# A reordered attention query loop: residual convolution and value projection move between scores and transposes, the query projection between transposes and outputs

## Chip, cores and metric

One core of one Trainium2 chip runs the whole program. The metric is device time in microseconds (us) from the start of the program to its end; smaller is better. A profiled execution leaves a trace with every instruction's start and duration on the five engines: PE (TensorE matmul, with PEld its weight loads), DVE (VectorE), ACT (ScalarE), POOL (GpSimd) and SP (SyncE, which here only issues transfers).

## What is computed

The reference is a block of three residual parts on 32 items of 64 channels by 1024 tokens: a long convolution with a gated linear unit, an attention of the Nystrom kind, and a recurrent layer. The change lies in the attention's query half alone. Per item, with 8 heads of 16 and 32 landmarks:

```python
sim1 = einsum('bhid,bhjd->bhij', q, k_l)      # 1024 tokens x 32 landmarks, 8 heads
a1 = softmax(sim1, axis=-1)
out = a1 @ a2_inv @ (a3 @ v)                  # a2_inv and a3 @ v come from the stage before
res = conv(v, res_w)                          # 33 taps along the tokens, one filter per head
out = (out + res) @ w_out + b_out
return x + out
```

## The kernel before, in words

The program runs its stages one after the other; `attention` (lines 1355 to 1676) is the query half, after `landmarks` and before the recurrent layer's normalization. It works on 32 items, one per **pass** of `batch(bb, h, ...)`; h is 0 or 1, n = 2 bb + h is the item and p = n + 1 the number of the pass. Two items share the 128 partitions of the output, so the outputs of a pair are made once, in the pass with h = 0 that follows the pair. The hardware loops `Fori` of PE (line 1485), ACT (1555) and DVE (1670) hold two passes and run 14 times; the first two and the last two passes are written out.

Each engine runs its own fixed order, written by hand, and semaphores tie the orders together. PSUM is a ring of six banks: the list `USES` (lines 1340 and 1341) names the 18 uses of a pass in PE's order, with the engine that empties each ("v" DVE, "a" ACT). `begin(p, k)` makes PE wait until the use six places earlier is emptied, `filled` waits for PE to have done a use, `emptied` for its evacuation. A use's place in the list so decides which bank it gets and whom PE waits for.

PE in one pass before the change: the product with the pseudo-inverse (`mt`, L1444), the scores (`sim1`, L1453, four banks), the transposes of the **previous** item's softmax weights (`a1t`, L1419, four banks), with h = 0 the outputs of the previous pair (L1432 and L1434, two banks), the product with the output weights (`n2`, L1465), the residual convolution of this item (`res`, L1472 and L1473, two banks), and the query and the value projection of the **next** item (L1406 and L1407, two banks each).

DVE: the masked copy `mtb` (L1631), for each score bank a maximum and a subtraction (L1637, L1638), then for each of the four blocks `softmax1` (a sum L1644 and a reciprocal L1645); between blocks 1 and 2 the output evacuations (L1622, h = 0) and the copy of `n2` (L1653), between blocks 2 and 3 the transpose of `res` into `vc` (L1657), and last `value_blocks`, the transpose of the next item's values into `vb` (L1615).

ACT: `high` (L1547) puts the next item's input into `xs` as f16; then the exponentials (L1521) with the evacuations of the transposes (`weights`, L1517) between them; then `query_out` (L1502) and `value_out` (L1511) for the next item. POOL: `low` (L1575) writes the rest of the f16 split of `xs`; then the landmark operands `avb` and `kb` (L1579, L1568); then it multiplies the four softmax blocks by their reciprocals (L1593), each after DVE's `softmax1` of the block. SP loads two tiles of the residual input (L1389) after each second output evacuation.

`t.q`, `t.v`, `t.vb`, `t.kb` and `t.xs` are single buffers; `t.e1`, the softmax weights, is double over h.

Of the kernel before, what the change touches and what calls it, by code (L numbers as in the profile page):

```python
# [7 lines left out]
F32 = mybir.dt.float32  # L8
# [992 lines left out]
def landmarks(nc, a, ps):  # L1001
# [3 lines left out]
    with ExitStack() as ctx:  # L1005
# [334 lines left out]
USES = [("mt", "v"), ("sim1", "v"), ("sim1", "v"), ("sim1", "v"), ("sim1", "v"), ("a1t", "a"), ("a1t", "a"), ("a1t", "a"), ("a1t", "a"),  # L1340
        ("out", "v"), ("out", "v"), ("n2", "v"), ("res", "v"), ("res", "v"), ("q", "a"), ("q", "a"), ("v", "a"), ("v", "a")]
# [14 lines left out]
def attention(nc, a, ps, res_d):  # L1356
# [3 lines left out]
    with ExitStack() as ctx:  # L1360
        t = alloc(nc, ctx, "at", dict(
            xs=([P, L], F16), q=([P, L], F32), v=([P, L + Q], F32), vc=([P, 2, L], F32), vb=([P, Q, L // Q + 1], F32),
# [18 lines left out]
        AHEAD = {"p": use("q"), "a": 4, "v": PER["v"]}  # L1381

        with nc.Block() as block:
# [8 lines left out]
            def _(pe):  # L1392
# [17 lines left out]
                def transposes(p, n, h):  # L1410

                    for u in range(4):
                        o = begin(p, use("a1t", u))
                        pe.wait_ge(s.a1, 4 * n + u + 1)
                        for hh in range(2):
                            for j in range(2):
                                c = 256 * hh + P * j
                                src = t.e1[:, h, u, H * j + HH * hh:H * j + HH * hh + HH, :].rearrange("p h m -> p (h m)")
                                mm = pe.matmul(o[:, c:c + P], src, a.ident[:, :], start=True, stop=True, is_transpose=True)  # L1419
                        mm.then_inc(s.ps, 3 if h == 0 and u == 3 else 1)  # L1420

                def outputs(p):

                    emptied(pe, p - 1, use("res", 1))
# [12 lines left out]
                def batch(bb, h, first, last):  # L1437
# [11 lines left out]
                    for u in range(4):  # L1449
                        o = begin(p, use("sim1", u))  # L1450
                        for j in range(2):
                            tl = 2 * u + j
                            mm = pe.matmul(o[:, 256 * j:256 * j + 256], t.q[:, P * tl:P * tl + P],  # L1453
                                           t.kb[:, :, :].rearrange("p h m -> p (h m)"), start=True, stop=True)
                        mm.then_inc(s.ps, 7 if first and u == 3 else 1)
                    if first:
                        emptied(pe, p, use("sim1", 3))
                    else:
                        transposes(p, n - 1, 1 - h)
                        if h == 0:  # L1460
                            outputs(p)
# [19 lines left out]
                project(0, "q")  # L1481
                project(0, "v")
                batch(0, 0, True, False)
                batch(0, 1, False, False)
                with pe.Fori(1, HB - 1) as bb:
                    batch(bb, 0, False, False)
                    batch(bb, 1, False, False)
                batch(HB - 1, 0, False, False)
                batch(HB - 1, 1, False, True)
                emptied(pe, B, use("a1t", 3))  # L1490
                emptied(pe, B, use("res", 1))
                transposes(B + 1, B - 1, 1)
                outputs(B + 1)

            @block.scalar
            def _(act):
                def query_out(p):

                    for e in range(2):
                        k = use("q", e)  # L1500
                        filled(act, p, k)
                        act.activation(t.q[:, BK * e:BK * e + BK], bank[k % NRING], ACT.Identity, scale=1.0 / SC,  # L1502
                                       bias=a.bqkv[:, 0:1]).then_inc(s.aa, 1)

                def value_out(p):
                    for e in range(2):
                        k = use("v", e)
                        filled(act, p, k)
                        if e == 0 and (not isinstance(p, int) or p):
                            act.wait_ge(s.vbl, p)  # L1510
                        act.activation(t.v[:, Q // 2 + BK * e:Q // 2 + BK * e + BK], bank[k % NRING], ACT.Identity, scale=1.0 / SC,  # L1511
                                       bias=a.bqkv[:, 2:3]).then_inc(s.aa, 5 if e == 1 and isinstance(p, int) and p == 0 else 1)
# [10 lines left out]
                def batch(bb, h, first, last):  # L1523
# [24 lines left out]

                act.sem_inc(s.aa, AHEAD["a"])
                high(0, 0, 0)  # L1550
                query_out(0)
                value_out(0)
                batch(0, 0, True, False)
                batch(0, 1, False, False)
                with act.Fori(1, HB - 1) as bb:
                    batch(bb, 0, False, False)
                    batch(bb, 1, False, False)
                batch(HB - 1, 0, False, False)
                batch(HB - 1, 1, False, True)
# [50 lines left out]
            def _(dve):  # L1610
# [14 lines left out]
                def batch(bb, h, first, last):  # L1625
# [7 lines left out]
                    for u in range(4):  # L1633
# [5 lines left out]
                                          ALU.subtract).then_inc(s.av, 3 if u == 3 and (first or h == 1) else 1)  # L1639
# [8 lines left out]
                    softmax1(1)  # L1648
                    if h == 0 and not first:
# [18 lines left out]
                batch(0, 0, True, False)  # L1668
                batch(0, 1, False, False)
                with dve.Fori(1, HB - 1) as bb:  # L1670
                    batch(bb, 0, False, False)
                    batch(bb, 1, False, False)
                batch(HB - 1, 0, False, False)
                batch(HB - 1, 1, False, True)
# [298 lines left out]
```

## Time and profile before

| | us |
|---|---|
| median of 3 runs | 4464.02 (4463.25 to 4472.85) |
| the profiled execution, time | 4459.41 |
| the profiled execution, span of the trace | 4457.9 |
| PE busy in the span (42878 matmul records) | 3666.9, 82% |
| DVE busy | 2419.5, 54% |
| ACT busy | 1851.8, 42% |
| POOL busy | 656.4, 15% |
| convolution and gated unit, and all that comes before attention's query half | 0 to about 3117 |
| `attention`, from its first projection to its last output evacuation | 3117.7 to 3683.1 |
| recurrent layer's normalization and its loop | 3684 to 4458 |

How to read it: busy shares are averages over stages that have different limits, so the question is asked inside the attention stage. A timeline row gives the start, the duration and what ended the idle time before it; matmul ends are modelled and overlap the next start, so the distance between two starts is what a piece of work really occupies on PE. The trace also gives the clock that TensorE was granted, 1.00 being 2.4 GHz and 0.50 being 1.2 GHz. The recurrent loop (line 1848) makes 4096 matmuls, each with a weight load, in its 16 trips.

### The profile page before, as it was taken

The numbers are of one execution on the slowest core, as the hardware profiler recorded it, in microseconds if no ns is written. First come the engines' busy times: TensorE is split into PE (matmuls) and PEld (weight loads), VectorE is DVE, ScalarE is ACT, GpSimd is POOL, SyncE is SP. The second block draws the span as 40 slices with busy tenths as digits, with TensorE's granted clock in tenths as the row PEclk, the third lists the DMA queues.
The fourth block names the chain that finished last, engine by engine and source line by source line (L and its number), as shares of the span: only waits on it lengthen the run. The fifth ranks groups of instructions, "written<-read, shape, count | busy, mean of one in ns | idle before, by whom it ended". The sixth has DMA issues, their size and how long they took to land. (4 is left out here: it accounts for less than half of the span.)

```text
span 4457.9 us, 105195 instructions
## 1 busy us (share of the span) xinstructions
PE 3666.9 (82%) x42878; PEld 1937.3 (43%) x42878; DVE 2419.5 (54%) x3201; ACT 1851.8 (42%) x3379; POOL 656.4 (15%) x845
## 2 busy tenths in 40 slices
PE   0399999999999999999994579999888887555554
PEld 0144444444444444444441268887545553233332
DVE  6356666656666666666543865554777774211211
ACT  0234544444444544444432425444444444333332
POOL 0111111111111111111101212212434430000000
PEclk9799999999999999999996779999999999555555
DMA  6523332323332323333304200000000000000000
GB/s 119 110 69 85 76 72 72 89 70 82 79 75 72 90 70 74 77 76 81 84 10 86 75 2 3 3 3 3 15 14 19 14 14 1 0 19 0 19 19 19
DMA packets 95254, 218.39 MB, mean 49 GB/s; under 512 B 38844, under 2 KB 47172, under 8 KB 94884
## 3 DMA queue, kind: packets, MB, share of 16 engines
q1 hardware_dynamic: 65379, 124.35, 12.0%
q0 software_dynamic: 29504, 88.48, 8.1%
q8 instruction: 308, 5.05, 0.5%
q14 instruction: 63, 0.51, 0.0%
HBM read 49.06 MB, written 25.37 MB: 17 GB/s over the span
## 5 line engine op out<-in xcount | busy, mean ns | idle before, releaser
L450 PE MATMUL ps<-conv_hi,cw_glu_hi 128*128 128x512 f16 x2048 | 779.6, 381 | 4.8 <-DVE conv_lo L681 4.8
L451 PE MATMUL ps<-conv_lo,cw_glu_hi 128*128 128x512 f16 x2048 | 777.5, 380 | 0.0
L452 PE MATMUL ps<-conv_hi,cw_glu_lo 128*128 128x512 f16 x2048 | 777.1, 379 | 0.0
L1854 PE MATMUL ps<-rn_yx,fw_vw 128*32 128x32 f32 x4096 | 331.4, 252 | 298.5 <-ACT rn_yx L1866 296.3
L691 DVE SCALAR_TENSOR_TENSOR conv_th<-ps,cw_bglu,conv_th 128x512 f32<-128x512 f32 x256 | 192.2, 751 | 432.4 <-PE ps L452 431.2
L379 POOL DMA_DIRECT2D conv_zb<-conv_zt x384 | 193.4, 510 | 1488.9 <-PE ps L435 872.6
L1854 PEld LDWEIGHTS ps<-rn_yx,fw_vw 128*32 128x32 f32 x4096 | 193.5, 141 | 436.5 <-ACT rn_yx L1866 434.1
L1866 ACT ACTIVATE rn_yx<-ps 64x32 f32<-64x32 f32 x1024 | 194.6, 190 | 433.7 <-PE ps L1854 433.7
L450 PEld LDWEIGHTS ps<-conv_hi,cw_glu_hi 128*128 128x128 f16 x2048 | 200.2, 98 | 344.6 <-DVE conv_sv L695 62.9
L435 PE MATMUL ps<-conv_zb,cw_toep 64*32 64x64 f32 x8192 | 284.0, 218 | 74.0 <-DMA conv_za<-conv_zt 64.4
L435 PEld LDWEIGHTS ps<-conv_zb,cw_toep 64*32 64x32 f32 x8192 | 243.6, 106 | 183.0 <-issue 183.0
L517 ACT ACTIVATE conv_zs<-ps,cw_benc 128x512 f32<-128x512 f32 x256 | 175.4, 685 | 331.8 <-PE ps L420 331.6
L452 PEld LDWEIGHTS ps<-conv_hi,cw_glu_lo 128*128 128x128 f16 x2048 | 200.6, 98 | 242.6 <-issue 1.4
L451 PEld LDWEIGHTS ps<-conv_lo,cw_glu_hi 128*128 128x128 f16 x2048 | 200.7, 98 | 216.8 <-issue 1.3
L535 ACT ACTIVATE conv_th<-ps,cw_bglu 128x512 f32<-128x512 f32 x256 | 175.4, 685 | 286.5 <-PE ps L452 285.3
L1874 DVE TENSOR_SCALAR rn_yx<-fw_xn 64x512 f32 (+1 forms) x64 | 37.9, 593 | 467.8 <-PE ps L1854 467.3
L524 ACT ACTIVATE conv_zo<-ps 128x512 f32<-128x512 f32 x256 | 152.7, 596 | 329.2 <-PE ps L435 329.2
L435 PE MATMUL ps<-conv_za,cw_toep 64*32 64x64 f32 x8192 | 283.9, 218 | 0.0
L470 PE MATMUL ps<-conv_sv,cw_wc 128*32 128x512 f32 x1536 | 271.0, 605 | 1.0 <-ACT conv_sq L541 1.0
L471 PE MATMUL ps<-conv_sq,cw_wc 128*32 128x512 f32 x512 | 267.6, 605 | 0.0
L671 DVE STREAM_TRANSPOSE conv_zt<-conv_zs 128x1024 f32<-128x1024 f32 x128 | 249.9, 2025 | 29.7 <-ACT conv_zs L517 29.2
L695 DVE SCALAR_TENSOR_TENSOR conv_sv<-ps,cw_bencs,conv_th 128x512 f32<-128x512 f32 x256 | 192.2, 751 | 121.4 <-PE ps L460 115.8
(342 smaller groups left out, 6482.5 us busy)
## 6 DMA issues: line engine op xcount, KB each, us to landing
conv_za<-conv_zt SPq DMA_DIRECT2D x128, 264.0 KB, 4.4
conv_zb<-conv_zt POOLq DMA_DIRECT2D x128, 264.0 KB, 4.8
conv_za<-conv_zt SPq DMA_DIRECT2D x256, 131.9 KB, 5.4
conv_zb<-conv_zt POOLq DMA_DIRECT2D x256, 131.9 KB, 5.5
prep_xall<-in_x_dram SPq DMA_DIRECT2D x8, 1024.0 KB, 29.7
conv_xin<-in_x_dram SPq DMA_DIRECT2D x32, 256.0 KB, 3.4
conv_xo<-in_x_dram POOLq DMA_DIRECT2D x64, 128.0 KB, 2.7
conv_tokens<-conv_xo POOLq DMA_DIRECT2D x64, 128.0 KB, 2.5
```

The source lines that it names most:

```text
L379: eng.dma_start(out[:, lag:], src[:, 0:Q * K1 - lag]).then_inc(landed[b][c], 16)
L435: mm = pe.matmul(TP[o:o + Q, NBLK * ii:NBLK * ii + NBLK], w.toep[C * r:C * r + C, 2 * c + q, ch, :], z[C * r:C * r + C, :, ch, 1:K1], star ...
L450: pe.matmul(o, w.glu_hi[:, k, col], t.hi[:, par, k, tok], start=(k == 0), stop=False)
L451: pe.matmul(o, w.glu_hi[:, k, col], t.lo[:, par, k, tok], start=False, stop=False)
L452: mm = pe.matmul(o, w.glu_lo[:, k, col], t.hi[:, par, k, tok], start=False, stop=(k == CH - 1))
L470: pe.matmul(D[o:o + Q, :], w.wc[:, m, o:o + Q], t.sv[:, n % 2, :], **f)
L471: pe.matmul(D[C + Q:P, :], w.wc[:, m, C + Q:P], t.sq[:, n % 2, :], **f).then_inc(s.dec_ps, 1)
L671: dve.transpose(t.zt[:, b, :, 1:K1].rearrange("p i k -> p k i"), t.zs[:, L * b:L * b + L].rearrange("p (k l) -> p k l", l=Q)).then_inc(s.t ...
L691: link(dve.scalar_tensor_tensor(out=th, in0=G[2 * (n % 2)], scalar=w.bglu[:, m:m + 1], in1=th, op0=ALU.add, op1=ALU.mult))
L695: dve.scalar_tensor_tensor(out=t.sv[:, n % 2, :], in0=RP, scalar=w.bencs[:, m:m + 1], in1=th, op0=ALU.add, op1=ALU.add).then_inc(s.s_ready, 1)
L1854: mm = pe.matmul(ps[k:k + Q, n % 8, 0:B], f.vw[:, k:k + Q], t.yx[:, n, :], start=True, stop=True)
L1866: act.activation(t.yx[0:C, (n + 1) % NCH, :], ps[0:C, n % 8, 0:B], ACT.Sigmoid).then_inc(s.y, 1)
```

## The change

Nothing is computed differently. PE's order in a pass becomes: `mt`, scores, value projection of the next item, residual convolution of this item, transposes of the previous item, query projection of the next item, outputs (h = 0), `n2`. `USES` follows, so the banks and the waits that stand behind them change. DVE runs three `softmax1` blocks, the transpose of `res`, `value_blocks`, the fourth `softmax1`, then the output evacuations and the copy of `n2`. ACT runs three exponentials, `value_out`, the fourth exponential, the four evacuations of the transposes, `query_out`. `high` now waits for the query projection, which is the last reader of `xs`. Because `res` of a new pair is now written into `vc` ahead of the old pair's outputs, `vc` is doubled and takes an index `par` that alternates from pair to pair; so that it is a constant in the code, a loop body holds four passes and the loops run 7 times. POOL's and SP's code stays as it is. In the first pass the value projection comes ahead of the query projection. The amounts in the semaphore steps (`skip`) keep the counters in line with the list.

```diff
-USES = [("mt", "v"), ("sim1", "v"), ("sim1", "v"), ("sim1", "v"), ("sim1", "v"), ("a1t", "a"), ("a1t", "a"), ("a1t", "a"), ("a1t", "a"),
-        ("out", "v"), ("out", "v"), ("n2", "v"), ("res", "v"), ("res", "v"), ("q", "a"), ("q", "a"), ("v", "a"), ("v", "a")]
+USES = [("mt", "v"), ("sim1", "v"), ("sim1", "v"), ("sim1", "v"), ("sim1", "v"), ("v", "a"), ("v", "a"), ("res", "v"), ("res", "v"),
+        ("a1t", "a"), ("a1t", "a"), ("a1t", "a"), ("a1t", "a"), ("q", "a"), ("q", "a"), ("out", "v"), ("out", "v"), ("n2", "v")]
...
-            xs=([P, L], F16), q=([P, L], F32), v=([P, L + Q], F32), vc=([P, 2, L], F32), vb=([P, Q, L // Q + 1], F32),
+            xs=([P, L], F16), q=([P, L], F32), v=([P, L + Q], F32), vc=([P, 2, 2, L], F32), vb=([P, Q, L // Q + 1], F32),
...
-        AHEAD = {"p": use("q"), "a": 4, "v": PER["v"]}
+        AHEAD = {"p": use("v"), "a": 0, "v": PER["v"]}
...
-                            mm = pe.matmul(o[C * g:C * g + C, :], a.wout[:, g, C * g:C * g + C], t.vc[:, g, tok], start=False, stop=True)
+                            mm = pe.matmul(o[C * g:C * g + C, :], a.wout[:, g, C * g:C * g + C], t.vc[:, par, g, tok], start=False, stop=True)
...
                     emptied(pe, n, use("q", 1))
                     for u in range(4):
                         o = begin(p, use("sim1", u))
+                        if u == 2 and h == 0 and not first:
+                            emptied(pe, n, use("a1t", 1))
                         for j in range(2):
                             tl = 2 * u + j
                             mm = pe.matmul(o[:, 256 * j:256 * j + 256], t.q[:, P * tl:P * tl + P],
                                            t.kb[:, :, :].rearrange("p h m -> p (h m)"), start=True, stop=True)
-                        mm.then_inc(s.ps, 7 if first and u == 3 else 1)
-                    if first:
-                        emptied(pe, p, use("sim1", 3))
-                    else:
-                        transposes(p, n - 1, 1 - h)
-                        if h == 0:
-                            outputs(p)
+                        mm.then_inc(s.ps, 3 if last and u == 3 else 1)
+                    if not last:
+                        pe.wait_ge(s.xs, n + 2)
+                        project(p, "v")
+                    pe.wait_ge(s.vbl, n + 1)
+                    for e in range(2):
+                        src = t.vb[:, DH * e:DH * e + DH, :]
+                        o = begin(p, use("res", e)).rearrange("p (i k) -> p i k", i=DH)
+                        pe.matmul(o, a.taps[:, e, 1, :], src[:, :, :-1], start=True, stop=False)
+                        pe.matmul(o, a.taps[:, e, 0, :], src[:, :, 1:], start=False, stop=True).then_inc(s.ps, 5 if first and e == 1 else 1)
+                    if not first:
+                        transposes(p, n - 1, 1 - h, 4 if last else 0)
+                    if not last:
+                        project(p, "q", 2 if first or h == 1 else 0)
+                    if h == 0 and not first:
+                        outputs(p, 1 - par)
                     o = begin(p, use("n2"))
                     emptied(pe, p, use("mt"))
                     for hh in range(2):
                         mm = pe.matmul(o[:, C * hh:C * hh + C], t.mtb[:, HH * hh:HH * hh + HH, :].rearrange("p h m -> p (h m)"),
                                        a.wout[:, h, C * h:C * h + C], start=True, stop=True)
-                    mm.then_inc(s.ps, 1)
-                    pe.wait_ge(s.vbl, n + 1)
-                    for e in range(2):
-                        src = t.vb[:, DH * e:DH * e + DH, :]
-                        o = begin(p, use("res", e)).rearrange("p (i k) -> p i k", i=DH)
-                        pe.matmul(o, a.taps[:, e, 1, :], src[:, :, :-1], start=True, stop=False)
-                        pe.matmul(o, a.taps[:, e, 0, :], src[:, :, 1:], start=False, stop=True).then_inc(s.ps, 10 if last and e == 1 else 1)
-                    if not last:
-                        pe.wait_ge(s.xs, n + 2)
-                        project(p, "q")
-                        project(p, "v")
+                    mm.then_inc(s.ps, 10 if last else 1)
...
+                with pe.Fori(0, HB // 2 - 1) as it:
+                    for e in range(2):
+                        for h in range(2):
+                            batch(it * 2 + (1 + e), h, False, False, 1 - e)
...
-                    exps(p, 0, h)
-                    exps(p, 1, h)
-                    if not first:
-                        weights(p, 0, 1 - h)
-                    exps(p, 2, h)
-                    if not first:
-                        weights(p, 1, 1 - h)
+                    for u in range(3):
+                        exps(p, u, h)
+                    if not last:
+                        value_out(p, 4 if first else 0)
                     exps(p, 3, h)
                     if not first:
-                        weights(p, 2, 1 - h)
-                        weights(p, 3, 1 - h, 4 if last else 0)
+                        for u in range(4):
+                            weights(p, u, 1 - h, 4 if last and u == 3 else 0)
                     if not last:
-                        query_out(p)
-                        value_out(p)
+                        query_out(p, 2 if isinstance(n, int) and n == B - 2 else 0)
...
-                        filled(act, n - 1, use("v", 1))
+                        filled(act, n - 1, use("q", 1))
...
                     softmax1(0)
                     softmax1(1)
+                    softmax1(2)
+                    k = use("res")
+                    filled(dve, p, k + 1)
+                    dve.transpose(t.vc[:, par, h, :].rearrange("p (k l) -> p k l", l=Q), pair(k).rearrange("p (i k) -> p k i", i=Q)).then_inc(s.av, 4 if first or h == 1 else 2)
+                    if not last:
+                        value_blocks(p)
+                    softmax1(3)
                     if h == 0 and not first:
                         outputs(p, bb - 1)
                     k = use("n2")
                     filled(dve, p, k)
-                    dve.tensor_copy(t.n2[:, h, :, :], bank[k % NRING][:, 0:2 * C].rearrange("p (e n) -> p e n", e=2)).then_inc(s.av, 1)
-                    softmax1(2)
-                    k = use("res")
-                    filled(dve, p, k + 1)
-                    dve.transpose(t.vc[:, h, :].rearrange("p (k l) -> p k l", l=Q), pair(k).rearrange("p (i k) -> p k i", i=Q)).then_inc(s.av, 7 if last else 2)
-                    softmax1(3)
-                    if not last:
-                        value_blocks(p)
```

The same loop form stands on ACT and DVE; `value_out`, `query_out`, `transposes` and `project` get a `skip` argument for the counters, and the first and last passes are called with par 0 and 1.

## Rows read from the trace of the kernel before

**Rows 1.** Busy by stretch: PE, PEld, DVE, ACT, POOL, granted clock; stage, then one stretch (PE).

```profile
3118.00:3672.00 554.00, 481.00 (x2135) 281.38 (x2134) 412.12 (x667) 249.40 (x411) 224.42 (x222) 0.97 0.06 15
...
3316.00:3320.00 4.00, 2.97 (x10) 0.65 0.00 0
```

**Rows 2.** Timeline of PE in one pair of passes: start, us, line, idle before.

```profile
3364.96 0.63 PE L1444 MATMUL ps<-aw_zt,at_avb 128*128 x4
...
3373.81 1.94 PE L1432 MATMUL ps<-at_a1t,at_n 128*64 128x512 f32 x8 [1.74 <-ACT at_a1t L1517]
...
3379.11 0.66 PE L1465 MATMUL ps<-aw_wout,at_mtb 128*128 128x64 f32 x4
3379.61 1.08 PE L1472 MATMUL ps<-at_vb,aw_taps 128*128 128x512 f32 x2
...
3383.10 0.38 PE L1406 MATMUL ps<-at_xs,aw_wqkv_hi 128*128 128x512 f16 x1
...
3384.82 0.58 PE L1444 MATMUL ps<-aw_zt,at_avb 128*128 x4
...
3388.78 1.04 PE L1419 MATMUL ps<-aw_ident,at_e 128*128 128x128 f32 x8
...
3391.32 0.65 PE L1419 MATMUL ps<-aw_ident,at_e 128*128 128x128 f32 x4 [0.67 <-DVE at_e L1638]
...
3399.02 0.63 PE L1444 MATMUL ps<-aw_zt,at_avb 128*128 x4
```

**Rows 3.** Timeline of PE: starts of five passes (their first matmuls).

```profile
3121.11 0.90 PE L1444 MATMUL ps<-aw_zt,at_avb 128*128 128x32 f32 x4
...
3153.03 0.63 PE L1444 MATMUL ps<-aw_zt,at_avb 128*128 x4
...
3309.14 0.58 PE L1444 MATMUL ps<-aw_zt,at_avb 128*128 x4
3326.29 0.63 PE L1444 MATMUL ps<-aw_zt,at_avb 128*128 x4
...
3637.36 0.53 PE L1444 MATMUL ps<-aw_zt,at_avb 128*128 128x32 f32 x4
```

**Rows 4.** Timeline of DVE in one pass, and its last row in the stage.

```profile
3388.15 0.40 DVE L1631 TENSOR_TENSOR at_mtb<-ps,aw_headmask 128x256 f32<-128x256 f32 x1
...
3393.82 0.68 DVE L1644 TENSOR_REDUCE at_sm<-at_e 128x16 f32<-128x512 f32 x1
...
3395.53 0.23 DVE L1653 COPY at_n<-ps 128x128 f32<-128x128 f32 x1
...
3397.52 1.25 DVE L1657 STREAM_TRANSPOSE at_vc<-ps 128x1024 f32<-128x1024 f32 x1 [0.89 <-PE ps L1473]
...
3400.34 2.11 DVE L1615 STREAM_TRANSPOSE at_vb<-at_v 128x1056 f32<-128x1056 f32 x1 [0.71 <-ACT at_v L1511]
3402.26 0.44 DVE L1631 TENSOR_TENSOR at_mtb<-ps,aw_headmask 128x256 f32<-128x256 f32 x1
...
3682.35 0.75 DVE L1622 SCALAR_TENSOR_TENSOR aw_x<-ps,aw_bout,at_tin 128x512 f32<-128x512 f32 x1 [1.75 <-PE ps L1434]
```

**Rows 5.** Instructions by line in the stage: busy us, mean ns | idle before, releaser.

```profile
L1593 POOL TENSOR_TENSOR at_e<-at_e,at_sm 128x512 f32<-128x512 f32 x127 | 131.0, 1047 | 293.1 <-DVE at_sm L1645 293.1
...
L1517 ACT ACTIVATE at_a1t<-ps 128x512 f32<-128x512 f32 x124 | 68.9, 581 | 0.0
...
L1575 POOL TENSOR_TENSOR at_xs<-aw_x,at_xs 64x1024 f16<-64x1024 f16 (+1 forms) x31 | 66.0, 2129 | 27.1 <-ACT at_xs L1547 27.1
...
L1502 ACT ACTIVATE at_q<-ps,aw_bqkv 128x512 f32<-128x512 f32 x64 | 40.6, 683 | 175.9 <-PE ps L1407 175.9
```

**Rows 6.** Branches at the ends of PE's loops: duration ns min/median/max.

```profile
L502 PEldq COMPARE_BRANCH  x6: 83/3470/3685, 635.2 to 1983.7; - x6
...
L1485 PEldq COMPARE_BRANCH  x14: 76/208/243, 3184.1 to 3634.4; - x14
...
L1848 PEldq COMPARE_BRANCH  x16: 76/208/208, 3853.3 to 4442.1; - x16
```

More of the change, by code:

```diff
@@ L1408, in project, with transposes @@
                         mm.then_inc(s.ps, 1 + skip * e)
-                def transposes(p, n, h):
+                def transposes(p, n, h, skip=0):
                     for u in range(4):
@@ L1419, in transposes, with outputs @@
                                 mm = pe.matmul(o[:, c:c + P], src, a.ident[:, :], start=True, stop=True, is_transpose=True)
-                        mm.then_inc(s.ps, 3 if h == 0 and u == 3 else 1)
-                def outputs(p):
-                    emptied(pe, p - 1, use("res", 1))
+                        mm.then_inc(s.ps, 1 + skip if u == 3 else 1)
+                def outputs(p, par):
+                    emptied(pe, p - 1, use("n2"))
                     for e in range(2):
@@ L1433, in outputs, with batch @@
                         for g in range(2):
-                            mm = pe.matmul(o[C * g:C * g + C, :], a.wout[:, g, C * g:C * g + C], t.vc[:, g, tok], start=False, stop=True)
+                            mm = pe.matmul(o[C * g:C * g + C, :], a.wout[:, g, C * g:C * g + C], t.vc[:, par, g, tok], start=False, stop=True)
                         mm.then_inc(s.ps, 1)
-                def batch(bb, h, first, last):
+                def batch(bb, h, first, last, par):
                     n = bb * 2 + h
@@ L1466, in batch, with query_out @@
                                        a.wout[:, h, C * h:C * h + C], start=True, stop=True)
-                    mm.then_inc(s.ps, 1)
-                    pe.wait_ge(s.vbl, n + 1)
-                    for e in range(2):
-                        src = t.vb[:, DH * e:DH * e + DH, :]
-                        o = begin(p, use("res", e)).rearrange("p (i k) -> p i k", i=DH)
-                        pe.matmul(o, a.taps[:, e, 1, :], src[:, :, :-1], start=True, stop=False)
-                        pe.matmul(o, a.taps[:, e, 0, :], src[:, :, 1:], start=False, stop=True).then_inc(s.ps, 10 if last and e == 1 else 1)
-                    if not last:
-                        pe.wait_ge(s.xs, n + 2)
-                        project(p, "q")
-                        project(p, "v")
+                    mm.then_inc(s.ps, 10 if last else 1)
                 pe.sem_inc(s.ps, AHEAD["p"])
                 pe.wait_ge(s.xs, 1)
[L1481 to L1489, printed above, removed]
+                project(0, "v", 6)
+                project(0, "q", 3)
+                batch(0, 0, True, False, 0)
+                batch(0, 1, False, False, 0)
+                with pe.Fori(0, HB // 2 - 1) as it:
+                    for e in range(2):
+                        for h in range(2):
+                            batch(it * 2 + (1 + e), h, False, False, 1 - e)
+                batch(HB - 1, 0, False, False, 1)
+                batch(HB - 1, 1, False, True, 1)
                 emptied(pe, B, use("a1t", 3))
-                emptied(pe, B, use("res", 1))
-                transposes(B + 1, B - 1, 1)
-                outputs(B + 1)
+                emptied(pe, B, use("n2"))
+                transposes(B + 1, B - 1, 1, 2)
+                outputs(B + 1, 1)
             @block.scalar
             def _(act):
-                def query_out(p):
+                def query_out(p, skip=0):
                     for e in range(2):
@@ L1502, in query_out, with value_out @@
                         act.activation(t.q[:, BK * e:BK * e + BK], bank[k % NRING], ACT.Identity, scale=1.0 / SC,
[L1503 to L1505 removed]
+                                       bias=a.bqkv[:, 0:1]).then_inc(s.aa, 1 + skip * e)
+                def value_out(p, skip=0):
                     for e in range(2):
@@ L1511, in value_out @@
                         act.activation(t.v[:, Q // 2 + BK * e:Q // 2 + BK * e + BK], bank[k % NRING], ACT.Identity, scale=1.0 / SC,
-                                       bias=a.bqkv[:, 2:3]).then_inc(s.aa, 5 if e == 1 and isinstance(p, int) and p == 0 else 1)
+                                       bias=a.bqkv[:, 2:3]).then_inc(s.aa, 1 + skip * e)
                 def weights(p, u, h, skip=0):
@@ L1521, in exps, with batch @@
                     act.activation(t.e1[:, h, u, :, :], t.e1[:, h, u, :, :], ACT.Exp).then_inc(s.ex1, 1)
-                def batch(bb, h, first, last):
+                def batch(bb, h, first, last, par):
                     n = bb * 2 + h
@@ L1623, in outputs, with batch @@
                                                  in1=t.tin[:, BK * e:BK * e + BK], op0=ALU.add, op1=ALU.add).then_inc(s.av, 1)
-                def batch(bb, h, first, last):
+                def batch(bb, h, first, last, par):
                     n = bb * 2 + h
@@ L1638, in batch @@
                         dve.tensor_tensor(t.e1[:, h, u, :, :], sim, t.mx[:, u, :].unsqueeze(2).to_broadcast([P, 2 * H, LM]),
-                                          ALU.subtract).then_inc(s.av, 3 if u == 3 and (first or h == 1) else 1)
+                                          ALU.subtract).then_inc(s.av, 1)
                     def softmax1(u):
@@ L1652, in batch @@
                     filled(dve, p, k)
-                    dve.tensor_copy(t.n2[:, h, :, :], bank[k % NRING][:, 0:2 * C].rearrange("p (e n) -> p e n", e=2)).then_inc(s.av, 1)
-                    softmax1(2)
-                    k = use("res")
-                    filled(dve, p, k + 1)
-                    dve.transpose(t.vc[:, h, :].rearrange("p (k l) -> p k l", l=Q), pair(k).rearrange("p (i k) -> p k i", i=Q)).then_inc(s.av, 7 if last else 2)
-                    softmax1(3)
-                    if not last:
-                        value_blocks(p)
+                    dve.tensor_copy(t.n2[:, h, :, :], bank[k % NRING][:, 0:2 * C].rearrange("p (e n) -> p e n", e=2)).then_inc(s.av, 8 if last else 1)
                 dve.sem_inc(s.av, AHEAD["v"])
@@ L1667, in _ @@
                 value_blocks(0)
[L1668 to L1674, printed above, removed]
+                batch(0, 0, True, False, 0)
+                batch(0, 1, False, False, 0)
+                with dve.Fori(0, HB // 2 - 1) as it:
+                    for e in range(2):
+                        for h in range(2):
+                            batch(it * 2 + (1 + e), h, False, False, 1 - e)
+                batch(HB - 1, 0, False, False, 1)
+                batch(HB - 1, 1, False, True, 1)
                 outputs(B + 1, HB - 1)
```

18 lines of the change are left out of this document (9 added, 9 removed).

## The prediction, made before the changed kernel ran

> **What bounds the kernel now.** The page shows PE busy 82% of the span, an average over stages, so I asked first for the busy time of the attention stage alone [rows 1]: PE 481 of 554 us, DVE 412, ACT 249, POOL 224. No engine is full, so waits set the time, and the second view is PE's timeline of one pair [rows 2]. A pass with outputs (call it A, h = 0) runs from 3364.96 to 3384.82, 19.86 us; one without (B) to 3399.02, 14.20: a pair is 34.06 us. What PE really does is read as distances between starts: product and scores 3.96 (3384.82 to 3388.78), outputs 5.30 (3373.81 to 3379.11), n2 0.50, residual convolution 3.49, the two projections 1.72. Four transposes take 0.39 (1.04 for eight less 0.65 for four); with something for their drain I count 1.70 per pass. A pass is 11.37, plus 5.30 in A: **28.04 us of PE work per pair, 6.0 of idle**. The idle lies at the transposes and just behind them: 0.67 until DVE has emptied a score bank, 1.74 until ACT has evacuated the transposes [rows 2].
>
> Third, DVE's timeline [rows 4]. A pass costs it 5.67 to the end of the subtractions (3388.15 to 3393.82), 0.855 for each of four softmax steps (two in 3393.82 to 3395.53), 0.23 for the n2 copy, 1.25 for the transpose of res, 1.92 for value_blocks (3400.34 to 3402.26): 12.5, and 1.5 for two output evacuations of 0.75 in A, so 26.5 per pair. DVE stands idle before the transpose of res, waiting for PE, while PE had stood before DVE: the two engines wait on each other by turns. PE has nothing independent to do between scores and transposes; the convolution and the projections, which could fill this, come later in its queue.
>
> **What each edit does.** Work per pass is the same on all engines; only order, banks and loop form change. I lay the new orders out by hand with the pieces above, each start being the later of the engine's freedom and its last input. Times count from PE's start of the pass.
>
> B, entered with DVE at 0.65: product and scores to 3.96; values to 4.83; convolution to 8.32 (its banks are free: DVE has done two score blocks by 3.7); transposes to 10.0, without a wait, because their score banks were emptied by 6.4 and ACT has emptied the value banks by 6.9. DVE ends the subtractions at 6.3, three softmax steps at 8.9, the transpose of res at 10.15. **The query projection now sits behind this**: it needs the banks of res, so PE waits 0.2, projects until 11.1, and n2 ends the pass at 11.6. DVE still has value_blocks, the fourth softmax and the n2 copy: 13.1.
>
> A, starting there: scores need both query evacuations. ACT empties the transposes from 9.05 at about 0.55 each, start to start (0.581 long [rows 5]) to 11.2, then two query halves of 0.68, ready at 12.5: PE waits 0.45. Next comes the wait for xs, formerly at the end of the pass and **now in its middle, with values, convolution, transposes, queries, outputs and n2 queued behind it on PE, and DVE's transposes behind those**. POOL's input split cannot start before its fourth multiply, which hangs on the fourth softmax, now DVE's last step but one: 13.0 in B's time, 1.05 for the multiply, 2.13 for the split [rows 5], so 4.8 in A's; PE is ready at 4.45 and waits about 0.4. Convolution to 9.2, transposes to 10.9; DVE, which started its maxima 1.0 later than in B, ends the transpose of res at 11.2: wait 0.35. Queries to 12.1, outputs to 17.4, n2 to 17.9; DVE evacuates behind the outputs and is ready for B's product at 18.5, 0.6 into B. That closes the cycle.
>
> Sum 17.9 + 11.6 = 29.5; I add 0.3 for hand-overs that this layout rounds away: **29.8 us per pair**, bounded below by PE's 28.04, and above by 31.5 if each of the four waits is about 0.4 longer. POOL (7 us of work a pass) and ACT (8) stay hidden. The loop through xs, values, convolution, both transposes on DVE, fourth softmax and multiply is 12.2 us long, so B's average cannot fall under that either; A's slack covers it. SP is not moved past anything; its loads go out behind the second output evacuation as before and have a pair's time to land.
>
> The doubled vc costs space only. Four passes per body halve 14 branches to 7. A branch takes 0.208 us at the median today [rows 6] on PE's sequencer, and no gap is seen at 3399.02, where the loop turns [rows 2]. Bounds: a gain of 7 x 0.2 = 1.5 to a loss of 7 x 3.47 = 24, the 3.47 being the convolution loop's branch on a much longer body. The nearest row is the recurrent loop: 4096 matmuls and as many weight loads in 16 trips, 512 instructions a body, and 0.208 us. The new attention body has (2135 + 2134) / 32 x 4 = 534 by [rows 1], so I take nothing.
>
> The Trainium skill ("Runtime: NRT & Kernel Launch", section "Instruction fetch mechanics") says that a taken branch whose target is outside the current two-page window forces a fetch of that page before execution goes on, with pages of 256 instructions. By it the doubled body, past 512 with its waits, would pay, and the gain would be the 24 us of the upper bound smaller. By the recurrent loop's rows it does not, and the fourth rival below keeps the case.
>
> **Clock.** Fourteen pairs from 3153.03 to 3637.36 took 484.33 [rows 3], 7.5 more than 14 x 34.06. The extra lies where the granted clock fell: it is 0.65 in 3316 to 3320 [rows 1], a mix of 2.4 and 1.2 GHz, right behind the transposes and their waits, and the B pass of 3309.14 took 17.15, 2.95 above 14.20 [rows 3]. The new order shortens that thin stretch from about 5 us to 2, so I take these falls as gone, with the bounds: they stay (0) or come in each pair.
>
> **The sum.** Pairs: 14 x (34.06 - 29.8) = 59.6. Clock: 7.5. First two passes, 3121.11 to 3153.03, 31.9 now: the first loses the wait for the fourth score bank and becomes about 13 (DVE's 12.5 set it), the second 12.4: 6.5. From 3637.36 to 3683.10, 45.7 now [rows 3, 4]: a last A of 18.1, then a last B and the final transposes and outputs of 19.5 (scores and convolution 7.5, DVE's path to the fourth softmax 11.0, multiply 1.05, last transpose 0.5, outputs 5.3, evacuation 0.75, hand-overs): 8.1. Total 81.7. The profiled execution took 4459.4, so 4377.7; the runs' median stands 4.6 above it, giving **4382**.
>
> **Rivals.** First, the order is right but the clock falls more often: one fall of 2.95 in each of 15 pairs adds 44 to the forecast, which counts none: 4426. For it: PE still pauses at the queries, next to transposes. Against: the pauses are shorter than the 5 us that went through nearly all passes without a fall. Chance 0.08. Second, **slower than before**: the same at both pauses, one behind the transposes of every pass and another at the mid-pass wait for xs, or one fall that lasts twice as long: about 31 falls of 2.95 are 91, so 4473. It decides from 28 falls on (82 / 2.95); only 7.5 us of the whole stage are such loss today. Chance 0.03. Third, the waits at xs, res and queries are larger, 31.5 or more per pair: 24 more, 4406; the mid-pass wait speaks for it. 0.12. Fourth, each turn of the loop stalls PE for a fetch, 24 more, 4406: 0.05. Fifth, the change doesn't do what it says, since some bank still ties the transposes to a late evacuation, and PE's idle stays: 4464, 0.02. My forecast keeps 0.70.
>
> **Range and chances.** The low end takes pairs of 28.5, nearly PE's work, 18 less: 4364. The high end takes 31.5 per pair or the fetch stalls, with the present falls kept: 4382 + 24 + 7.5, some 4414. That leaves out the many falls and the two last cases, and some 0.05 below. A change under 0.2% (9 us) is about what a measurement of this kernel cannot tell from none. Faster by more: all but the slower rival and the fifth, 0.94; within: 0.03; slower: 0.03.
>
> **What would show it.** In the changed profile: A near 17.9 and B near 11.8 between starts of the product; no idle at the transposes; a short wait of the values for POOL's xs in A only, and of the queries for DVE's transpose of res; ACT's wait before the query evacuation, 175.9 us today [rows 5], cut; the branch still near 0.2; the stage's clock at 1.00 after its first microseconds. POOL's multiplies will still wait for DVE, as their 293.1 us do now, at no cost. I am wrong if a pair takes over 31.5, if values wait over 1 us for xs, if the granted clock shows falls in most pairs, or if PE stands at the transposes still.

## The result, and the profile after

The changed kernel takes 4389.99 us (median of 4 runs, 4388.61 to 4391.3) against 4464.02 before, 74 us less between the medians; the ratio of the runs is 0.9828, 95% interval 0.9809 to 0.9847, or 68 to 85 us. A fourth run of the kernel before, 6253.76 us, is left out as a slow one. The forecast was 4382 in 4364 to 4414.

The attention stage accounts for it. From its first projection to its last evacuation it took 565.4 us before (3117.7 to 3683.1) and 488.8 after (3125.9 to 3614.65): 76.6 us less. The code ahead of it is the same in both and took 8.2 us longer in this execution. That is no part of the change: in the last two traces of the experiments the stage begins at 3129.2 in the kernel before and at 3123.6 in the changed one.

The pass lengths answer to [rows 2, 3]. The first fence is PE's timeline of the changed kernel, one pass with outputs (A) and one without (B), all of PE's rows that start a piece or follow a pause.

```profile
3305.97 0.58 PE L1444 MATMUL ps<-aw_zt,at_avb 128*128 x4
3306.74 3.72 PE L1455 MATMUL ps<-at_kb,at_q 128*128 128x256 f32 x16 [0.19 <-ACT at_q L1504]
3311.29 0.39 PE L1406 MATMUL ps<-at_xs,aw_wqkv_hi 128*128 128x512 f16 x1 [0.84 <-POOL at_xs L1573]
...
3315.60 1.91 PE L1419 MATMUL ps<-aw_ident,at_e 128*128 128x128 f32 x16
3317.34 0.38 PE L1406 MATMUL ps<-at_xs,aw_wqkv_hi 128*128 128x512 f16 x1
...
3318.30 1.94 PE L1432 MATMUL ps<-at_a1t,at_n 128*64 128x512 f32 x8
...
3324.10 0.58 PE L1444 MATMUL ps<-aw_zt,at_avb 128*128 x4
3324.52 3.70 PE L1455 MATMUL ps<-at_kb,at_q 128*128 128x256 f32 x16
...
3332.35 1.91 PE L1419 MATMUL ps<-aw_ident,at_e 128*128 128x128 f32 x16
3334.82 0.39 PE L1406 MATMUL ps<-at_xs,aw_wqkv_hi 128*128 128x512 f16 x1 [0.56 <-DVE at_vc L1650]
...
3336.08 0.58 PE L1444 MATMUL ps<-aw_zt,at_avb 128*128 x4
```

A is 18.13 us (19.86 before), B 11.98 (14.20), the pair 30.11 instead of 34.06. The sixteen transposes now stand in one row without a pause, where before the last four of B had waited 0.67 for DVE and in A the outputs behind the transposes 1.74 for ACT [rows 2]. Three pauses are left: 0.19 for the query evacuation, 0.84 for the input split on POOL in A, 0.56 for DVE's transpose of res in B.

DVE's timeline of the same stretch, the rows around its own pauses:

```profile
3315.87 1.25 DVE L1650 STREAM_TRANSPOSE at_vc<-ps 128x1024 f32<-128x1024 f32 x1
3317.04 2.07 DVE L1613 STREAM_TRANSPOSE at_vb<-at_v 128x1056 f32<-128x1056 f32 x1
...
3324.72 0.42 DVE L1629 TENSOR_TENSOR at_mtb<-ps,aw_headmask 128x256 f32<-128x256 f32 x1
3325.66 0.69 DVE L1635 TENSOR_REDUCE at_mx<-ps 128x16 f32<-128x512 f32 x1 [0.52 <-PE ps L1455]
...
3333.51 1.25 DVE L1650 STREAM_TRANSPOSE at_vc<-ps 128x1024 f32<-128x1024 f32 x1
...
3337.26 0.25 DVE L1643 RECIPROCAL at_sm<-at_sm 128x16 f32<-128x16 f32 x1
```

In B it waits 0.52 for the first score bank, and then works without a pause through the transpose of res (3333.51) to the fourth reciprocal and on into the next A, but for 0.31 before the masked copy at 3337.97, where its loop turns.

By stretch, the stage after (columns as in [rows 1]), then PE's branch at its loop's end:

```profile
3126.00:3615.00 489.00, 460.94 (x2176) 282.73 (x2174) 411.25 (x672) 249.81 (x416) 225.93 (x224) 0.99 0.07 17
...
3155.00:3577.00 422.00, 399.95 (x1910) 245.43 (x1909) 360.39 (x589) 219.58 (x367) 199.66 (x196) 1.00 0.07 18
```

```profile
L1486 PEldq COMPARE_BRANCH  x7: 76/208/222, 3214.7 to 3576.2; - x7
```

PE is busy 461 of 489 us where it had been 481 of 554: it is idle 28 us instead of 73, and its busy time for the same matmuls is 20 less, with no low clock between 3155 and 3577. The branch costs what it did with half the body [rows 6].

### The profile page after: what moved, and what is told of

The parts are those of the page before. It is cut to its first block and busy times, and to the rows that moved or that the text cites. A ratio compares the mean times of both kernels' runs of the same rounds, so it can differ in the third digit from the quotient of the medians.

```text
span 4389.5 us, 105132 instructions
## 1 busy us (share of the span) xinstructions
PE 3643.7 (83%) x42878; PEld 1941.4 (44%) x42878; DVE 2414.9 (55%) x3201; ACT 1852.9 (42%) x3379; POOL 657.7 (15%) x845
## 3 DMA queue, kind: packets, MB, share of 16 engines
q1 hardware_dynamic: 65379, 124.35, 12.2%
## 5 line engine op out<-in xcount | busy, mean ns | idle before, releaser
L1873 DVE TENSOR_SCALAR rn_yx<-fw_xn 64x512 f32 (+1 forms) x64 | 37.7, 590 | 468.0 <-PE ps L1853 467.5
L671 DVE STREAM_TRANSPOSE conv_zt<-conv_zs 128x1024 f32<-128x1024 f32 x128 | 249.9, 2026 | 29.5 <-ACT conv_zs L517 29.1
```

Of the source, the lines that this page charges most:

```text
L671: dve.transpose(t.zt[:, b, :, 1:K1].rearrange("p i k -> p k i"), t.zs[:, L * b:L * b + L].rearrange("p (k l) -> p k l", l=Q)).then_inc(s.t ...
```

## Experiments

**Two closed chains.** The trace after suggests that no single pause sets the pair. One chain runs from the values in A (3311.29) through PE without a pause to B's first score bank, on DVE (3325.66) to the fourth reciprocal (3337.5), on POOL through the fourth multiply and the split, to the next A's values 30.1 us after the first. The other runs on DVE from B's first maximum through two passes to A's transpose of res (ending at 3317.12), then through PE's queries (3317.34), outputs and next scores back to B's first maximum. It is as long or a little shorter: A's queries start 0.22 after the end of that transpose, where B's start 0.06 after theirs (3334.82). To test it, each chain was cut alone, and then both.

*low_early* cuts the first: POOL makes the split one multiply earlier.

```diff
                     if not last:
-                        low(bb if h == 0 else bb + 1, 1 - h, n + 1)
...
                     for u in range(4):
+                        if u == 3 and more:
+                            pool.wait_ge(s.a1, 4 * n + 3)
+                            low(bb + 1, h, n + 2)
+                            pool.wait_ge(s.xs, n + 3)
                         pool.wait_ge(s.r1, 4 * n + u + 1)
```

> POOL writes the rest of the input split one multiply earlier, ahead of the fourth softmax block instead of behind it, so the values no longer wait for xs in the passes with outputs (1.0 us between the end of the scores and the first value projection there). Theory (two closed chains of nearly equal length set the pair of 30.11 us; this cuts only the one that runs values, rest of the pass on PE, scores, a pass of DVE, fourth multiply, split, values): the other chain, DVE without a pause through two passes, transpose of res, queries, outputs, next scores, stands right behind, so the pair goes to about 29.9 to 30.0 and the time by 2 to 4 us at most. Rival (each wait of PE is a cost of its own): the 1.0 us goes from each of 15 pairs, the pair is 29.1 and the time 15 us less.

4383.23 us (4380.7 to 4386.8), ratio 0.9811 (0.9795 to 0.9827). The 14 pairs between the third and the last but one pass took 419.42 us, 29.96 each, against 421.55: 2.1 us in all, as the theory has it. The average hides two lengths, 29.84 and 30.11, by turns (PE's timeline of this kernel, starts of three A passes):

```profile
3301.62 0.58 PE L1444 MATMUL ps<-aw_zt,at_avb 128*128 x4
...
3331.46 0.58 PE L1444 MATMUL ps<-aw_zt,at_avb 128*128 x4
...
3361.56 0.58 PE L1444 MATMUL ps<-aw_zt,at_avb 128*128 x4
```

The long ones are those in which DVE's loop turns and pauses 0.31 (here at 3333.33). So the second chain is 0.27 shorter than the first, and equal to it where DVE's loop turns; the changed kernel shows no such alternation, as the first chain holds it at 30.11 either way. The median lies 6.8 under the changed kernel's, but the stage is only 1.9 shorter (486.85 against 488.75); the rest lies in code that is the same. The wait for xs is gone from A, and PE waits for the transpose of res in its place (PE's timeline of this kernel, an A pass):

```profile
3332.23 3.72 PE L1455 MATMUL ps<-at_kb,at_q 128*128 128x256 f32 x16 [0.19 <-ACT at_q L1504]
...
3342.82 0.39 PE L1406 MATMUL ps<-at_xs,aw_wqkv_hi 128*128 128x512 f16 x1 [0.83 <-DVE at_vc L1654]
```

*q_banks* cuts the second: the queries get the two banks outside the ring.

```diff
                     j = k - NRING
-                    if j >= 0:
+                    if USES[k][0] == "q":
+                        if not isinstance(p, int) or p:
+                            emptied(pe, p - 1, k)
+                        return bank[NRING + k - use("q")]
+                    if j + NU in (use("q"), use("q", 1)):
+                        emptied(pe, p - 1, j + NU - NRING)
+                    elif j >= 0:
...
-                        act.activation(t.q[:, BK * e:BK * e + BK], bank[k % NRING], ACT.Identity, scale=1.0 / SC,
+                        act.activation(t.q[:, BK * e:BK * e + BK], bank[NRING + e], ACT.Identity, scale=1.0 / SC,
```

> The query projection gets the two PSUM banks that the ring leaves unused, so it no longer waits for DVE's transpose of res (0.77 us in each pass without outputs). Theory of the two chains: the chain through xs is untouched; PE comes earlier to its wait for xs and waits longer there: pair 30.0 to 30.1, time within 2 us of the changed kernel. Rival (each wait is a cost of its own): 0.77 us from each of 15 pairs, pair 29.3, 11.5 us less.

4388.43 us (4386.99 to 4392.31), ratio 0.9825 (0.9809 to 0.9842): no change. B falls to 11.25, A rises to 18.86, and the pair stays at 30.11. What B saves, A waits (PE's timeline of this kernel):

```profile
3303.96 3.72 PE L1461 MATMUL ps<-at_kb,at_q 128*128 128x256 f32 x16 [0.40 <-ACT at_q L1510]
3309.03 0.39 PE L1412 MATMUL ps<-at_xs,aw_wqkv_hi 128*128 128x512 f16 x1 [1.35 <-POOL at_xs L1579]
```

*both* holds the two edits together.

> The early input split and the separate banks for the queries together. Theory of the two chains: both are cut, and only now the time falls by more than the two runs alone give: PE's 28.04 us of work and DVE's order behind the outputs leave a pair of 28.6 to 28.9, some 20 us less than the changed kernel, about 4370. Rival (each wait a cost of its own): the sum of the two single runs and no more.

4363.7 us (4358.86 to 4364.47), ratio 0.9765 (0.9749 to 0.9781), 26 us under the changed kernel; the stage is 23.7 shorter (465.1). The pair is 28.59 (A 17.34, B 11.25): 1.52 less, where the two edits alone gave 0.15 and 0. The rival, each wait a cost of its own, falls on all three runs. In steady state PE is nearly full and the only pause of a pair that the timeline shows is 0.39 before A's scores (busy by stretch, then PE's timeline):

```profile
3160.00:3560.00 400.00, 394.48 (x1905) 247.05 (x1903) 359.44 (x591) 217.49 (x365) 200.43 (x197) 1.00 0.07 18
```

```profile
3322.45 3.71 PE L1461 MATMUL ps<-at_kb,at_q 128*128 128x256 f32 x16 [0.39 <-ACT at_q L1510]
```

**The loop form.** *body4* is the kernel before with four passes per body; the cut shows PE's loop, and ACT's and DVE's are changed alike.

```diff
-                with pe.Fori(1, HB - 1) as bb:
-                    batch(bb, 0, False, False)
-                    batch(bb, 1, False, False)
+                with pe.Fori(0, HB // 2 - 1) as it:
+                    for e in range(2):
+                        for h in range(2):
+                            batch(it * 2 + (1 + e), h, False, False)
```

> The order of before, with four passes in a loop body and 7 trips instead of two and 14; nothing else. Theory (the loop form costs nothing at this size): pair 34.06 as before, branch at 0.2 us, time within what the clock's falls make of a run (some 8 us). Rival (a fetch at each turn): PE's branch some 3.5 us in each of 7 trips, up to 24 us more.

4467.22 us (10 runs, 4455.72 to 4474.74), ratio 1.0003 (0.9993 to 1.0012). Pairs are 34.02 to 34.07 but for the first, 37.24, in which the granted clock falls, and the branch stays at its old median:

```profile
L1485 PEldq COMPARE_BRANCH  x7: 76/208/222, 3222.1 to 3630.8; - x7
```

**Which move carries the gain.** *q_last* puts the queries back to the end and leaves the rest of the change (main lines).

```diff
-        ("a1t", "a"), ("a1t", "a"), ("a1t", "a"), ("a1t", "a"), ("q", "a"), ("q", "a"), ("out", "v"), ("out", "v"), ("n2", "v")]
+        ("a1t", "a"), ("a1t", "a"), ("a1t", "a"), ("a1t", "a"), ("out", "v"), ("out", "v"), ("n2", "v"), ("q", "a"), ("q", "a")]
...
-                    if not last:
-                        project(p, "q", 2 if first or h == 1 else 0)
                     if h == 0 and not first:
                         outputs(p, 1 - par)
...
+                    if not last:
+                        project(p, "q")
```

> One part of the change undone: the query projection goes back to the end of the pass, behind n2; convolution and values stay between scores and transposes. Theory: these two carry the gain, since they fill the time in which DVE works on the scores. Without the queries in the middle PE no longer waits for DVE's transpose of res, but that was not on a closed chain by itself; instead the next scores wait for the query evacuation at the start of the passes without outputs, about 0.45 us on the chain through xs: pair 30.5 to 30.6, time 6 to 8 us above the changed kernel. Rival (moving the queries is an equal part of the gain): pair over 32.

4402.17 us (4397.94 to 4405.48), ratio 0.9859 (0.984 to 0.9878), 12 us above the changed kernel; pairs of 30.8. So moving the convolution and the values brings 34.06 to 30.8, and the queries' move on top of them 0.7 more; the convolution and the values were not tried apart. The pair is 0.2 over what was expected, since the expected 0.45 before B's scores was 0.75 (B's scores start 1.17 after its first matmul here, 0.42 in the changed kernel):

```profile
3323.75 0.53 PE L1444 MATMUL ps<-aw_zt,at_avb 128*128 x4
3324.92 3.71 PE L1453 MATMUL ps<-at_kb,at_q 128*128 128x256 f32 x16 [0.64 <-ACT at_q L1504]
```

*q_only* is the order of before with the queries alone moved (main lines).

```diff
-        ("out", "v"), ("out", "v"), ("n2", "v"), ("res", "v"), ("res", "v"), ("q", "a"), ("q", "a"), ("v", "a"), ("v", "a")]
+        ("q", "a"), ("q", "a"), ("out", "v"), ("out", "v"), ("n2", "v"), ("res", "v"), ("res", "v"), ("v", "a"), ("v", "a")]
...
+                    if not last:
+                        pe.wait_ge(s.xs, n + 2)
+                        project(p, "q", 2 if first or h == 1 else 0)
+                    if h == 0 and not first:
+                        outputs(p)
...
-                        project(p, "q")
                         project(p, "v")
```

> The other part alone: the order of before, with the query projection moved between transposes and outputs; convolution and values stay at the end. Theory: little, as the queries then wait for DVE to empty the third and fourth score bank, and the time from scores to transposes stays empty: pair 33.5 to 34.1, time 0 to 8 us under before. Rival (the queries fill the 1.74 us before the outputs): 0.86 less in each pass with outputs and 0.9 in each without, pair 32.3, 26 us less.

4493.34 us (6 runs, 4489.09 to 4525.73), ratio 1.0076 (1.0048 to 1.0103): slower than before, which neither theory had. Two things came together. Without a fall of the clock a pair is 34.94, since the queries wait for the third and fourth score bank and push n2 onto a bank that ACT empties late. And the clock falls in most pairs: B takes 15.18 us without and 16.87 with a fall, and some A passes are 1.0 longer too; 14 pairs take 509.0 us, where 14 times 34.94 is 489.2. PE's timeline of one B and the granted clock of four stretches there (us, PE busy, clock):

```profile
3402.86 0.65 PE L1419 MATMUL ps<-aw_ident,at_e 128*128 128x128 f32 x4 [0.67 <-DVE at_e L1639]
3404.11 0.39 PE L1406 MATMUL ps<-at_xs,aw_wqkv_hi 128*128 128x512 f16 x1 [0.60 <-DVE at_e L1639]
...
3405.50 0.39 PE L1406 MATMUL ps<-at_xs,aw_wqkv_hi 128*128 128x512 f16 x1 [0.79 <-DVE at_e L1639]
...
3406.64 0.66 PE L1468 MATMUL ps<-aw_wout,at_mtb 128*128 128x64 f32 x4 [0.54 <-ACT at_a1t L1518]
3407.14 1.91 PE L1475 MATMUL ps<-at_vb,aw_taps 128*128 128x512 f32 x2
```

```profile
3396.00:3400.00 4.00, 4.00 (x22) 1.00 0.04 7
3400.00:3404.00 4.00, 2.60 (x18) 1.00 0.00 0
3404.00:3408.00 4.00, 2.57 (x10) 0.92 0.00 0
3408.00:3412.00 4.00, 4.00 (x8) 0.66 0.00 0
```

The convolution's first row is 1.91 us long here, against 1.08 at the upper clock [rows 2].

**Is it what PE does there that drops the clock?** *q_only_fill* is *q_only* with three matmuls that nobody reads ahead of each query half, in those pauses.

```diff
                     for e in range(2):
+                        if name == "q":
+                            for k in range(3):
+                                pe.matmul(bank[NRING + e], a.wqkv_hi[:, 0, :], t.xs[:, 0:BK], start=True, stop=True)
                         o = begin(p, use(name, e))
```

> The kernel with only the queries moved, and six further f16 matmuls of 512 columns per pass, three ahead of each query half, into the two unused banks; nothing reads them. They stand where PE waits for DVE anyway (0.6 and 0.8 us). In the kernel without them the passes of one kind take 15.18 us at a granted clock of 1.00 and 16.87 where it falls to 0.66 behind the thin stretch of transposes and waits, so 14 pairs take 509.0 us instead of 14 x 34.94 = 489.2. Theory (the falls come from what PE does in that stretch): they vanish, pairs of 34.9 to 35.2 throughout, the time some 18 us lower, near 4474. Rival (the falls come whatever PE does there): pairs of 34.9 to 37.7 as before, and the time not lower.

4472.25 us (10 runs, 4464.35 to 4480.22), ratio 1.0019 (1.0008 to 1.0031). Every pair is 34.91 to 34.94 and the 14 take 489.0 us, 20.0 less, with 192 more matmuls in the stage. In this order the falls are thus caused by what PE does in that stretch. The granted clock is 1.00 from 3140 to 3670. The last pass, which projects no queries and so has no filler, fits this: PE pauses 3.20 us there, and the granted clock is 0.50 from 3676 to 3680. The granted clock of the filled stretch:

```profile
3403.00:3407.00 4.00, 3.69 (x23) 1.00 0.00 0
3407.00:3411.00 4.00, 3.32 (x16) 1.00 0.00 0
3411.00:3415.00 4.00, 4.00 (x20) 1.00 0.00 0
```

PE is busy 3.3 to 3.7 of each 4 us where it was busy 2.6, and the clock stays at its upper level, 2.4 GHz.

**The two kernels once more.**

> The kernel before once more, for its clock alone. Theory (the falls are tied to the thin stretch of 5 us behind the scores, but which pass they hit changes from execution to execution): pairs of 34.06 with some passes longer by 1.5 to 3 us, at other places than in the first trace. Rival (they belong to fixed passes): the same three passes again.

One run, 4467.35 us. Three passes are long again, 17.16, 22.79 and 15.89, as in the first trace (17.15, 22.78, 15.89), but fourteen passes later than there: all pairs ahead of them are 34.04 to 34.07. The stage takes 561.9 us, 3.5 less than in the first trace; 2.9 of this lie at its end. There the first trace had one more fall, to a granted clock of 0.54 from 3665 to 3669 (its first convolution row in the last pass, then the same row in this trace):

```profile
3666.30 2.05 PE L1472 MATMUL ps<-at_vb,aw_taps 128*128 128x512 f32 x2 [0.68 <-ACT at_a1t L1517]
```

```profile
3677.15 1.10 PE L1472 MATMUL ps<-at_vb,aw_taps 128*128 128x512 f32 x2 [0.76 <-ACT at_a1t L1517]
```

The place changes, as the theory had it; that the pattern of three stays, neither alternative had. PE's timeline, where it begins:

```profile
3538.51 0.63 PE L1444 MATMUL ps<-aw_zt,at_avb 128*128 x4
3558.35 0.58 PE L1444 MATMUL ps<-aw_zt,at_avb 128*128 x4
3575.51 0.63 PE L1444 MATMUL ps<-aw_zt,at_avb 128*128 x4
```

> The changed kernel once more. Theory: no pass is longer than the others, pairs of 30.1 throughout, and the stage begins a few us earlier or later than 3125.9, as stages whose code is the same differ from execution to execution. Rival (the later start belongs to the change): it begins at 3125.9 again, 8 us behind before.

One run, 4389.12 us. All pairs are 30.05 to 30.16, and the stage again takes 488.7 us; it begins at 3123.6. Over the eleven traces the span less the stage is 3892.5 to 3904.0 us, with nothing changed in that code; the two traces of the kernel before are the two ends of this range.

## Why the prediction was right, and where it missed

**Order and cover: right, but for POOL.** Transposes without a pause, DVE's work on the scores covered by values and convolution, a pause for xs in A only: all seen. ACT is hidden but for the 0.19 before A's scores. POOL does not stay hidden: its fourth multiply and its split lie on the chain that sets the pair, as low_early and both show. The bulk of the gain is the pair, and q_last shows that convolution and values bring most of it.

**The pair, 29.8 forecast, 30.11 measured, 4.3 us over 14 pairs.** The layout itself gave 29.5, and the chain through xs shows which of its terms were mis-sized. The first is in B. The layout let DVE begin its maxima at 0.98, right after the masked copy, though the first score bank is filled only at 1.56 (3324.10 to 3325.66), 0.58 later; in A the same wait was reckoned. That is the 0.52 pause on DVE. It moved the transpose of res, and PE waits 0.56 for it in B, not 0.2; through the fourth softmax it moved POOL's work as well. The second is on POOL. From the end of DVE's fourth softmax to A's values the layout gave 3.4 us (13.0 to 16.4 in B's time; its own terms, 13.0 + 1.05 + 2.13 - 11.6, make 4.6 in A's time and not the 4.8 that it writes). It took 3.9 (3307.39 to 3311.29), as 0.52 passes between the multiply and the split; POOL's loop turns there, and in the other kind of pass it is 0.28 (POOL's timeline of the changed kernel):

```profile
3307.47 1.05 POOL L1591 TENSOR_TENSOR at_e<-at_e,at_sm 128x512 f32<-128x512 f32 x1 [2.51 <-DVE at_sm L1643]
3309.04 2.13 POOL L1573 TENSOR_TENSOR at_xs<-aw_x,at_xs 64x1024 f16<-64x1024 f16 x1 [0.52 <-POOL at_e L1591]
```

So A's values start 1.0 late, not 0.4, just at the limit of 1 us that the prediction set itself (0.84 by the row of the pause). The third term erred the other way: A's queries find the transpose done, and the 0.35 forecast there is nil. Together 0.58 + 0.5 - 0.35 is 0.7 over the layout, where 0.6 was measured. The forecast of 29.8 came nearer than that because of the 0.3 added for hand-overs; this covered about half of the miss and was worked out from no row.

**The bound of the B chain: true, but not all of it.** The prediction saw one loop of 12.2 us per pass (the pieces that it names add up to 11.6) and gave A's slack to cover it. What holds the pair is two chains that span two passes and share DVE; the runs that cut one, the other and both show it (30.11 to 29.96, 30.11, 28.59).

**Clock: right in direction.** The stage of the changed kernel shows no fall behind its first passes in either trace, so the 7.5 us came. The narrower spread of its runs (2.7 us against 9.6) is no proof of that, as the code outside the stage alone differs by 11.4 us between traces. That the thin stretch causes the falls was argued then; q_only and q_only_fill show it for their order, and for the order of before it remains an inference from the same signs. The rivals with more falls did not occur here, but q_only is one: an order that lengthens the stretch is slower than before.

**Ends of the stage.** First two passes 26.2 (3129.26 to 3155.42), forecast 25.4; last two and the end 37.7, forecast 37.6. But of the 8.1 us booked there some 2.9 were one more clock fall of the first trace, which the prediction did not see: the same stretch takes 42.8 in before_again, against 45.7. Clock falls so were some 10.4 us of the gain between the two first traces, not 7.5. The sum over the stage was 81.7 forecast, 76.6 measured.

**Loop form: nothing, as taken.** PE's branch is at 0.208 in the changed kernel and in body4, whose time is unchanged. The Trainium skill ("Runtime: NRT & Kernel Launch", section "Instruction fetch mechanics") lets a taken branch out of the two-page window pay a fetch. With pages of 256 instructions and bodies of 534 on PE, the trace does not agree: the branch stays at 0.208.

Of the 8 us between 4382 and 4390, 5.1 is this shortfall of the stage; the rest is less than the code outside it differs from one execution to the next.

## What to carry to other kernels

When two engines wait on each other by turns, look for closed chains: follow the work from one instruction back to the same one a period later, and add up. A pause that lies on one of two chains of nearly equal length is worth little until the other is cut too (0.15 and 0 alone, 1.52 together). Count in such a chain what passes between two instructions of one engine and at its loop's turn. Put independent matmuls where another engine works on the scores, and when laying out an order by hand, reckon every input of a step in every kind of pass.

## What the hardware showed unexpectedly

Six matmuls per pass that nobody reads made a kernel 21 us faster (4493.34 to 4472.25), 20.0 of it in the 14 pairs, by keeping the clock at its upper level. The kernel before lost 7.5 us to the lower level in both of its traces, at different places but in the same three-pass pattern of 2.95, 2.92 and 1.69 us; the first trace lost 2.9 more at the stage's end. The turn of DVE's loop shows as a pause of 0.31 us in the changed kernel, where a copy of 0.23 stands ahead of it, and as none in the kernel before, where a transpose of 2.11 does (3400.34 to the copy at 3402.26, [rows 4]).
